# Attention tiles on four-head score blocks and column groups, row work moved to ScalarE, head rsqrt on ScalarE and GpSimd

**Trace summary.** The page is one execution under the profiler, slowest core; times in us unless marked ns, Lnnn a source line. Parts: engine busy times, 40 slices in busy tenths (PEclk is TensorE's granted clock), DMA queues, the critical chain, the costliest instruction groups (busy, mean ns, idle before and its releaser), DMA issues.

```text
span 1054.1 us, 21314 instructions
## 1 busy us (share of the span) xinstructions
PE 853.6 (81%) x6600; PEld 707.0 (67%) x6601; DVE 695.0 (66%) x1307; ACT 396.1 (38%) x910; POOL 506.2 (48%) x468
## 2 busy tenths in 40 slices
PE   2788899899999888616889888898898888797992
PEld 1455555555555555305889888788888878797982
DVE  4688899999999998495546446347447436463451
ACT  1244444444444444212334334334344334343431
POOL 1365566555655566132344445345445434544453
PEclk9999999999999999657998899999999989988997
DMA  7011111111111111231422432432423423223232
GB/s 228 10 21 31 31 30 30 32 33 40 30 30 30 30 30 37 67 108 32 101 48 45 105 45 52 101 50 51 105 45 52 104 45 100 51 41 50 42 55 36
DMA packets 74583, 58.10 MB, mean 55 GB/s; under 512 B 44200, under 2 KB 69816, under 8 KB 73528
## 3 DMA queue, kind: packets, MB, share of 16 engines
q0 software_dynamic: 18624, 26.11, 15.1%
q1 hardware_dynamic: 51064, 26.85, 8.8%
q10 hardware_dynamic: 4864, 4.75, 1.4%
HBM read 36.05 MB, written 21.64 MB: 55 GB/s over the span
## 4 chain that ended last, share of the span: by engine, by line
DMA 18%; issue 12%; PE 10%; POOL 3%; DVE 3%; ACT 3%; POOLq 1%; ACTq 1%; DVEq 0%
DMA out<-y,idx_s 14%; DMA gat<-rows,idx_g 4%; PE b_down L1187 2%; POOL gat L444 2%; PE b_gate L1175 2%; POOL out L455 1%; PE b_up L1175 1%; PE b_up L1170 1%; PE b_up L1169 1%; PE b_gate L1169 1%; DVE hf L953 1%; DVE sg L947 1%; PE b_gate L1170 1%; ACT wcol L594 1%; ACT y L620 1%
## 5 line engine op out<-in xcount | busy, mean ns | idle before, releaser
L444 POOL DMA_INDIRECT gat<-rows,idx_g x100 | 103.8, 1038 | 289.4 <-ACT wcol L594 243.8
L455 POOL DMA_INDIRECT out<-y,idx_s x96 | 159.4, 1660 | 33.2 <-issue 21.6
L415 POOL TENSOR_TENSOR kbd<-kt,hmask 128x1024 f32<-128x1024 f32 x64 | 122.1, 1929 | 71.9 <-ACT kt L519 71.9
L947 DVE SCALAR_TENSOR_TENSOR sg<-th,b_gate 128x512 f32<-128x512 f32 x96 | 66.0, 687 | 126.7 <-ACT th L601 126.4
L1187 PE MATMUL b_down<-w_hi,h_hi 128*128 128x256 f32 x384 | 113.2, 295 | 34.9 <-ACT y L620 32.0
L1169 PE MATMUL b_gate<-xh,w_hi 128*128 128x256 f32 x384 | 110.9, 309 | 30.6 <-issue 24.3
L609 ACT CAST h_hi<-hf 128x512 fp32r<-128x512 f32 x96 | 59.5, 620 | 161.4 <-DVE hf L953 161.3
L1187 PE MATMUL b_down<-w_hi,h_lo 128*128 128x256 f32 x384 | 110.6, 288 | 0.0
L1187 PE MATMUL b_down<-w_lo,h_hi 128*128 128x256 f32 x384 | 110.5, 288 | 0.0
L1170 PE MATMUL b_gate<-xh,w_lo 128*128 128x256 f32 x384 | 104.4, 291 | 0.0
L1187 PEld LDWEIGHTS b_down<-w_hi,h_hi 128*128 128x128 f32 x384 | 75.3, 196 | 40.6 <-issue 40.5
(11 more groups left out here) (163 smaller groups left out, 2086.7 us busy)
## 6 DMA issues: line engine op xcount, KB each, us to landing
w_raw<-w_ffn SPq DMA_DIRECT2D x8, 1536.0 KB, 7.5
rows<-x1n SPq DMA_DIRECT2D x32, 128.0 KB, 1.8
out<-acc SPq DMA_DIRECT2D x32, 128.0 KB, 1.8
cm<-ctx_t SPq DMA_DIRECT2D x64, 48.0 KB, 1.9
acc<-x ACTq DMA_DIRECT2D x1, 2048.0 KB, 12.4
gat<-rows,idx_g POOLq DMA_INDIRECT x100
acc<-x ACTq DMA_DIRECT2D x1, 1536.0 KB, 6.9
out<-y,idx_s POOLq DMA_INDIRECT x96, 3.8
```

The lines of the kernel that those rows point to most:

```text
L415: l = nc.gpsimd.tensor_tensor(kbd[p][:, b], kt[p][:, :, b, :].unsqueeze(2).broadcast_to([P, KD, HG, KEYS]), hmask[:].unsqueeze(1).unsqueez ...
L444: nc.gpsimd.indirect_dma_start(gat[:, s, :], None, rows, bass.IndirectOffsetOnAxis(idx_g[:, s:s + 1], 0)).then_inc(gathered, 16)
L455: nc.gpsimd.indirect_dma_start(out, bass.IndirectOffsetOnAxis(idx_s[:, s:s + 1], 0), y[:, s, :], None, compute_op=ALU.add).then_inc(added, 16)
L947: dve.scalar_tensor_tensor(sg[half][:], th[half][:], 1.0, gate, ALU.add, ALU.mult).then_inc(sg_done, 1)
```

**Timings so far.**

- time, median of 3 runs: 1056.19 us (1053.71 to 1056.7)
- profiled execution: 1055.9 us
- its span: 1054.1 us
- share of the span busy: TensorE, VectorE, ScalarE, GpSimd: 81%, 66%, 38%, 48%
- granted TensorE clock, mean; in 100 to 420 us; in 430 to 450 us: 0.942; 1.00; 0.50 to 0.52
- first and last second layernorm of a tile (`x1n` on VectorE): between 60 and 80 us; between 440 and 450 us
- in 150 to 390 us, on VectorE: masked values `vbd` x19: 13.0 us busy, 685 ns each
- in 150 to 390 us, on VectorE: three small Newton operations x19 each: 3.6, 3.6 and 3.4 us busy
- in 150 to 390 us, on GpSimd: division of probabilities `pr` x20, two operations: 29.5 and 12.4 us busy

**Reference program.**

```python
x_n = layernorm(x)
q = ln(heads(x_n @ Wq + bq)) * qn_w + qn_b
k, v = heads(ctx[:, :48] @ [Wk|Wv] + b);  k = ln(k) * kn_w + kn_b
kd, vd = heads(ctx[:, 48:] @ Wkv_dca + b); kd = ln(kd) * kn_dca_w + kn_dca_b
c = softmax(q k' / 4) v + softmax(q kd' / 4) vd
x = x + c @ Wo + bo
h = layernorm(x)
w = top_p(softmax(h @ router'), 0.9)
x = x + sum_e w[e] * ((silu(h @ gate[e]') * (h @ up[e]')) @ down[e]')
```

**Change tried.**

- Scores: keys are spread over blocks of four heads instead of eight (`QUAD`), so `kbd` is half as large, and the score matmuls take 64 rows of the array and 256 columns of output each instead of 128 rows and 512 columns. The order of the heads in the scores changes with it.
- Keys: the host stores a tile's context with the 96 main rows first and the 32 dca rows behind them. Keys are projected in four matmuls for 32 output rows each; the keys' and queries' biases come in one matmul.
- Values: each half of the output rows gets the even or the odd heads alone; ScalarE copies them into a `vbd` whose other places stay zero, and the mask goes.
- Row work: the two normalisations of tokens (`xn`, `x1n`) are ScalarE activations with scale and bias; GpSimd works out the bias in one more small operation.
- Head rsqrt: the epsilon is a 17th summand of the squares, ScalarE does Ln and Exp as before, and the Newton step is four GpSimd operations in place of four on VectorE.
- The pipeline has 7 stages instead of 6, and each engine's order of parts is new. `normalise_x`, `normalise_x1` and `values_diagonal` leave VectorE for ScalarE (the old ones are not shown in the diff, which is cut to its core).

```diff
-        STAGES = 6
+        STAGES = 7
...
-            def load_ctx(tile):
+            def load_keys(tile):
+                before_tile(sp, qk_ps, tile.t)
+                sp.dma_start(ck[tile.par][:], ctx_t[:, bass.ds(tile.t * P, P)]).then_inc(key_in[tile.par], 16)
+            def load_values(tile):
                 before_tile(sp, v_ps, tile.t)
-                b0 = tile.t * (BPT * KEYS)
-                src = ctx_t[:, bass.ds(b0, BPT * KEYS)].rearrange("p (b k) -> p b k", k=KEYS)
                 for buf, lo, hi in ((cm[tile.par], 0, KEYS_MAIN), (cd[tile.par], KEYS_MAIN, KEYS)):
-                    for copy in range(2):
-                        sp.dma_start(buf[:].rearrange("p (b c) k -> p b c k", c=2)[:, :, copy, lo:hi],
-                                     src[:, :, lo:hi]).then_inc(ctx_in[tile.par], 16)
+                    src = ctx_t[:, bass.ds(tile.t * P + lo * BPT, (hi - lo) * BPT)]
+                    sp.dma_start(buf[:, :, lo:hi], src.rearrange("p (b k) -> p b k", b=BPT)).then_inc(value_in[tile.par], 16)
             def store_rows(tile):
...
-            run_tiles(sp, [(0, load_ctx), (5, store_rows)])
+            run_tiles(sp, [(0, load_keys), (1, load_values), (5, store_rows)])
...
+                goes_on()
+                nc.gpsimd.tensor_scalar(rs2[p][:, 0:1], mv2[p][:, 0:1], rs2[p][:, 1:2], -1.0,
+                                        ALU.mult, ALU.mult).then_inc(rs2_done, 1)
             def rstd1(tile):
...
+                t, p = tile.t, tile.par
+                y, v, w = rsq[p][:, 1, :], rsq[p][:, 2, :], rsq[p][:, 0, :]
+                pool.wait_ge(rsqa_done, t + 1)
+                nc.gpsimd.tensor_tensor(v, y, y, ALU.mult).then_inc(nr_done, 1)
+                pool.wait_ge(nr_done, 3 * t + 1)
+                nc.gpsimd.tensor_tensor(v, v, ss[p][:], ALU.mult).then_inc(nr_done, 1)
+                pool.wait_ge(nr_done, 3 * t + 2)
+                goes_on()
+                nc.gpsimd.tensor_scalar(v, v, -0.5, 1.5, ALU.mult, ALU.add).then_inc(nr_done, 1)
+                pool.wait_ge(nr_done, 3 * t + 3)
+                nc.gpsimd.tensor_tensor(w, v, y, ALU.mult).then_inc(rsq_done, 1)
             def spread_keys(tile):
                 t, p = tile.t, tile.par
                 pool.wait_ge(qkt_done, t + 1)
                 before_tile(pool, s_ps, t)
-                for b in range(BPT):
-                    l = nc.gpsimd.tensor_tensor(
-                        kbd[p][:, b], kt[p][:, :, b, :].unsqueeze(2).broadcast_to([P, KD, HG, KEYS]),
-                        hmask[:].unsqueeze(1).unsqueeze(3).broadcast_to([P, KD, HG, KEYS]), ALU.mult)
-                l.then_inc(kbd_done, 1)
-            run_tiles(pool, [(4, normalise), (5, rstd2), (0, rstd1), (2, spread_keys)])
+                full = [P, KD * BPT, QUAD, KEYS]
+                nc.gpsimd.tensor_tensor(
+                    kbd[p][:].rearrange("p g b h k -> p (g b) h k"),
+                    kt[p][:].rearrange("p g b k -> p (g b) k").unsqueeze(2).broadcast_to(full),
+                    hmask[:].unsqueeze(1).unsqueeze(3).broadcast_to(full), ALU.mult).then_inc(kbd_done, 1)
+            run_tiles(pool, [(2, spread_keys), (5, rstd2), (1, rstd_heads), (0, rstd1), (3, normalise)])
             rest_weights(pool, 0, 0, range(3))
...
+                nc.scalar.activation(rsq[p][:, 0, :], ss[p][:], ACT.Ln).then_inc(ln_done, 1)
                 act.wait_ge(ln_done, t + 1)
                 nc.scalar.activation(rsq[p][:, 1, :], rsq[p][:, 0, :], ACT.Exp, scale=-0.5).then_inc(rsqa_done, 1)
+            def normalise_x(tile):
+                t, p = tile.t, tile.par
+                act.wait_ge(rs1_done, t + 1)
+                before_tile(act, xnt_ps, t)
+                goes_on()
+                nc.scalar.activation(xn[p][:], acc[:, bass.ds(t, 1), :].rearrange("p o d -> p (o d)"), ACT.Identity,
+                                     bias=rs1[p][:, 0:1], scale=rs1[p][:, 1:2]).then_inc(xn_done, 1)
+            def normalise_x1(tile):
+                t, p = tile.t, tile.par
+                act.wait_ge(rs2_done, t + 1)
+                before_tile(act, x1nt_ps, t)
+                if not isinstance(t, int) or t >= 2:
+                    act.wait_ge(rows_out[p], tile.i * 16)
+                goes_on()
+                nc.scalar.activation(x1n[p][:], acc[:, bass.ds(t, 1), :].rearrange("p o d -> p (o d)"), ACT.Identity,
+                                     bias=rs2[p][:, 0:1], scale=rs2[p][:, 1:2]).then_inc(x1n_done, 1)
+            def values_diagonal(tile):
+                t, p = tile.t, tile.par
+                act.wait_ge(v_ps, t + 1)
+                before_tile(act, c_ps, t)
+                for odd in (0, 1):
+                    half = slice(odd * KEYS, (odd + 1) * KEYS)
+                    l = nc.scalar.copy(vbd[p][half, :, :, odd, :],
+                                       b_v[half, 0, 0:D].rearrange("p (b a d) -> p b a d", b=BPT, a=PAIRS))
+                l.then_inc(vbd_done, 1)
...
-            run_tiles(act, [(1, squares), (2, scale_shift), (4, probs_t_first), (3, exponentials), (1, first_rstd),
-                      (0, evacuate_xnt), (4, probs_t_second), (5, evacuate_x1nt), (4, evacuate_context), (5,
-                      evacuate_logits)])
+            act.wait_ge(zeroed, 1)
+            run_tiles(act, [(3, values_diagonal), (2, scale_shift), (1, evacuate_xnt), (4, probs_t_first), (3, exponentials),
+                            (6, evacuate_x1nt), (1, squares), (4, probs_t_second), (6, evacuate_logits),
+                            (5, normalise_x1), (1, first_rstd), (4, evacuate_context), (0, normalise_x)])
...
             def sum_squares(tile):
                 t, p = tile.t, tile.par
                 ve.wait_ge(sq_done, t + 1)
-                before_tile(ve, ln_done, t)
-                dve.tensor_reduce(ss[p][:], sq[p][:].rearrange("p (h d) -> p h d", d=HD), AX.X, ALU.add).then_inc(ss_done, 1)
...
             def normalise_heads(tile):
                 t, p = tile.t, tile.par
-                ve.wait_ge(rsqa_done, t + 1)
-                v, y, w = rsq[p][:, 2, :], rsq[p][:, 1, :], rsq[p][:, 0, :]
-                dve.tensor_tensor(v, ss[p][:], eps_heads[:], ALU.add)
-                dve.scalar_tensor_tensor(w, y, -0.5, y, ALU.mult, ALU.mult).then_inc(nr_done, 1)
-                ve.wait_ge(nr_done, 3 * t + 1)
-                dve.tensor_tensor(v, v, w, ALU.mult).then_inc(nr_done, 1)
-                ve.wait_ge(nr_done, 3 * t + 2)
-                dve.scalar_tensor_tensor(w, v, 1.5, y, ALU.add, ALU.mult).then_inc(nr_done, 1)
-                ve.wait_ge(nr_done, 3 * t + 3)
+                ve.wait_ge(rsq_done, t + 1)
                 before_tile(ve, qkt_ps, t)
                 dve.tensor_tensor(qkn[p][:].rearrange("p (h d) -> p h d", d=HD),
                                   b_qk[:, 0, :].rearrange("p (h d) -> p h d", d=HD),
-                                  w.unsqueeze(2).broadcast_to([P, 2 * HEADS, HD]), ALU.mult).then_inc(qkn_done, 1)
+                                  rsq[p][:, 0, :].unsqueeze(2).broadcast_to([P, 2 * HEADS, HD]), ALU.mult).then_inc(qkn_done, 1)
             def sums(tile):
...
                 dve.reciprocal(rc[p][:], sm[p][:]).then_inc(rc_done, 1)
-            run_tiles(ve, [(5, residual_stats), (0, stats), (3, subtract_max), (0, normalise_x), (3,
-                      values_diagonal), (1, sum_squares), (5, normalise_x1), (1, normalise_heads), (3, sums)], biases)
+            run_tiles(ve, [(3, subtract_max), (5, residual_stats), (3, sums), (1, sum_squares), (0, stats),
+                           (1, normalise_heads)], biases)
...
             def scores(tile):
                 t, p = tile.t, tile.par
                 pe.wait_ge(kbd_done, t + 1)
                 before_tile(pe, sub_done, t, ago=1)
+                goes_on()
                 for g in range(KD):
                     for b in range(BPT):
                         rows = slice(b * SEQ, (b + 1) * SEQ)
-                        l = te.matmul(b_s[rows, g, :], qt[p][:, g, rows],
-                                      kbd[p][:, b, g].rearrange("p h k -> p (h k)"), start=True, stop=True)
+                        for r in range(P // (QUAD * HD)):
+                            quad = slice(r * QUAD * HD, (r + 1) * QUAD * HD)
+                            l = te.matmul(b_s[rows, r, g * QUAD * KEYS:(g + 1) * QUAD * KEYS], qt[p][quad, g, rows],
+                                          kbd[p][quad, g, b].rearrange("p h k -> p (h k)"), start=True, stop=True)
                 l.then_inc(s_ps, 1)
-            def keys_queries(tile):
+            def project_keys(tile):
                 t, p = tile.t, tile.par
                 if isinstance(t, int) and t == 0:
                     pe.wait_ge(prep, PREP_ALL)
-                pe.wait_ge(ctx_in[p], (tile.i + 1) * 64)
+                pe.wait_ge(key_in[p], (tile.i + 1) * 16)
                 before_tile(pe, qkn_done, t, ago=1)
-                keys = b_qk[:, 0, D:2 * D]
```

(99 more changed lines are left out.)

59 lines of the change are left out of this document (30 added, 29 removed).

**Predicted.** The prediction took VectorE to bound the attention stage, with TensorE next. A tile falls to about 9.5 us; 2.9 us times 32 tiles is 93 us off, giving 963 us, range 930 to 1000.

**Outcome.** Run time went down by 7.7%.

The changed kernel takes 974.57 us (median; 973.8 to 975.62) against 1056.22 us; the ratio is 0.9232, with an interval of 0.9215 to 0.9249. That is 81.6 us less.

A forecast was written before the change was run, and what follows sets the result against it.

The forecast's parts named there:

- VectorE bounds the attention stage: Attention stage: VectorE, busy 95.84 of 100 us against TensorE's 89.82, was taken as the bound, at 12.4 us a tile.
- 5.4 us a tile of VectorE's time as relief: Attention stage: normalisations, epsilon addition, masked value copy and Newton steps leave VectorE, 105 of 240 us; it falls to 6.5 us.
- The sizes that the prediction gave to the narrow matmuls: TensorE, per tile: scores 1.0 us less, values 0.8, keys and twin about 0.7; 11.1 us falls to about 8.6.
- Both long VectorE instructions are held by GpSimd: VectorE's x1 normalisation (1988 ns) and 128x32 addition (1886 ns) are held while GpSimd's head-spreading multiply (1928 ns) works.
- TensorE is the next limit, with its idle share of now: Attention stage after the change: TensorE's 8.6 us, its present idle share and somewhat more for handoffs make about 9.5 us.
- such a circle as the way to a slower kernel: Attention stage: head-normalisation handoffs over five engines loop in over 12.5 us a tile, about 1070 us; chance of slower 0.05.

**Why the prediction was right about the gain and wrong about its cause.**

**The time.** The forecast was 963 us in a range of 930 to 1000; 974.6 was measured. Faster was right. The tile was forecast at 9.5 us and takes 10.0, so the gain of 93 us came out as 81.6. The forecast took its 9.5 us from TensorE's work alone; the claim about VectorE entered that sum nowhere, which is why the time came out near although the claim was wrong.

**"VectorE bounds the attention stage" was wrong.** VectorE was busy 95.8 of 100 us, but that busy time gives way. With the same row work moved off VectorE alone, in the kernel before, VectorE was busy 62 of 100 us, a tile still took 12.54 us and the kernel 1069.7 us. With the epsilon addition alone taken out, VectorE was busy 89 and the time was 1058.1 us, the same. The prediction summed 5.4 us a tile of VectorE's time as relief; VectorE's load was not what the tile waited for.

**The main cause is TensorE's shorter work.** With the narrow score, key and value matmuls alone put into the kernel before, the time fell to 992.2 us, 64 of the 82 us: TensorE's work went from 11.3 to 8.6 us a tile and the tile from 12.54 to 10.53. Before, a tile was those 11.3 us and 1.3 us of waits inside TensorE's fixed order, 0.9 of them for ScalarE's copy of the first probabilities. TensorE's waits for it in the kernel before, in 110 to 310 us (in total, times, longest):

```profile
PE b_pt L1008 <- ACT pt L491: 14.5, 16, 1.2
```

The other 18 us came with the new order, the seventh stage and the moved row work together. They are 0.5 us a tile, and TensorE's busy time fell by as much (8.6 to 8.2 us), while its idle time hardly changed: 1.9 us a tile with the narrow matmuls alone and 1.8 in the changed kernel. What the new order and the moved row work do give is that TensorE can run without such waits once its work is longer: with scores, values and logits done twice in the changed kernel it was busy 98.8 of 100 us, at 10.2 us a tile. How those 18 us divide between order and row work was not tried. The sizes that the prediction gave to the narrow matmuls (8.6 us of TensorE left in all) were right to within half a microsecond (8.2 us).

**"Both long VectorE instructions are held by GpSimd" was right.** The normalisation of x1 took about 1.9 us and x's 404 ns for the same shape because one ran beside GpSimd's multiply of the keys. With the epsilon addition removed, the 1.9 us came up at the next Newton operation, or at the one behind it, ending with GpSimd's multiply; the normalisation that began 0.07 us ahead of GpSimd took 0.40 us. The Trainium skill, SBUF — State Buffer, section "Who interferes with whom", says that a VectorE instruction with two inputs in SBUF contends with a GpSimd instruction that reads SBUF, and that in a two-port mode whoever issues first gets the shared pair for the whole instruction. By those rules the trace agrees, for the held Newton operations (1.89 us against 0.19) and for the normalisation (1.83 us against 0.40). Recorded starts do not settle who issued first when they are very close: in the kernel before, an x1 normalisation recorded at 218.57 us, 0.02 us ahead of GpSimd's multiply, was held all the same and took 2.07 us. But a hold on an engine that isn't the limit costs nothing, and this one cost nothing.

**"TensorE is the next limit, with its idle share of now" was the mis-sized term.** It gave 9.5 us: 8.6 us of TensorE's work and 0.9 of idle time. Measured are 8.2 and 1.8 us, so the idle time was sized at half of what it is, and by luck the error of the work hid part of that. (At the idle share of before, 8.6 us of work is already 9.6 us, so the 9.5 held nothing more for the hand-offs, which the forecast meant to add.) The limit after the change is a circle of hand-offs, from the queries over squares, sums, Ln, Exp and the Newton step to the next queries, 10.0 us, in which no engine is busy over 82 of 100 us. Doing every score matmul twice, 0.9 us more of TensorE's work a tile, cost 0.03 us a tile (979.2 us). Putting the Newton step of the head rsqrt back on VectorE, three operations of 0.19 us in place of four of about 0.24 us with a hand-off more, took 1.1 us off the tile and 32.6 us off the kernel (942.0 us). What binds behind the Newton step is less the head normalisation than what stood behind it in GpSimd's order, the rsqrt of the token statistics, for which ScalarE waited 2.4 us a tile: the way from Exp to ScalarE's normalisation of x fell by 1.13 us, as the tile did, and that from Exp to the head normalisation only from 1.66 to 0.94 us. The prediction had named such a circle as the way to a slower kernel. It bound indeed, but at 10.0 us a tile and not at over 12.5. Of the parts of the change, the Newton step on GpSimd is the one that is shown to cost time.

**What to carry to other kernels.**

An engine that is busy 96% of a stage is the limit only if its busy time cannot shrink: look for instructions that take several times what the same shape takes elsewhere, and test by taking load off it alone. In a software pipeline where each engine works in a fixed order, add up the longest engine's work and the waits in its order, and then the circle of hand-offs from a tile's step to the same step of the next; here the longer of the two was the tile. In this circle the small operations were better placed on the engine that does the next step, and what another engine waited for should not have stood behind them in the order.

**What the runs showed of the hardware that was not expected.**

Four matmuls side by side on quarters of the array (64 rows, 64 columns) come close to a plain halving: 16 score passes with 256 output columns take 1.09 us, where 8 passes of 512 columns on halves took 1.94 us. The Trainium skill, TensorEngine Tiling (Array Packing), section "Theoretical Speedup", gives up to two times for a contraction of 64 or less; that agrees, at 1.8 times.

Whether VectorE is held for 1.4 us turned on less than 0.1 us: without the epsilon addition, an x1 normalisation that began 0.07 us ahead of GpSimd ran in 0.40 us, and GpSimd's pair of multiplies beside it took 3.94 us instead of 3.81. In the kernel before, one recorded only 0.02 us ahead was held and took 2.07 us.
